# Two cross attentions of a decoder: query products in three fp32r parts, tokens turned one block earlier, GpSimd's root placed later

## What was changed

Tokens and query weights are each split in a part rounded to fp32r and the rest (rounding on ScalarE, subtraction on GpSimd), and a query product is the sum of three fp32r products (rounded by rounded, rest by rounded, rounded by rest), six matmuls in place of two of float32. The context shares its room with xT, and the float32 weights share theirs with oT. The tokens of block n+3 are turned at the end of block n, where those of block n+2 were turned near its head. GpSimd's root of the variance moves out of outputs into a function of its own, called later in the block.

```diff
--- before.py
+++ after.py
@@ -906,7 +906,7 @@
 
     with ExitStack() as ctx:
         m = Room(nc, ctx, tag)
-        wq, wk = (m.sb(n, [P, 2, NQ * P]) for n in ("wq", "wk"))
+        wqh, wql = (m.sb(n, [P, 2, NQ * P], F32R) for n in ("wqh", "wql"))
         wv, wo = (m.sb(n, [P, 2, D]) for n in ("wv", "wo"))
         bq, bk = (m.sb(n, [P, NQ]) for n in ("bq", "bk"))
         bqs, bks = (m.sb(n, [P, NQ]) for n in ("bqs", "bks"))
@@ -914,7 +914,6 @@
         bo = m.sb("bo", [P, D])
         ident = m.sb("ident", [P, P])
         sel0, sel17 = (m.sb(n, [P, 1]) for n in ("sel0", "sel17"))
-        cx = m.sb("cx", [TK, B, D])
         cxT = m.sb("cxT", [P, 2, B * TK])
         mraw = m.sb("mraw", [P, B * TK // 4], mybir.dt.int32)
         mbias = m.sb("mbias", [P, B, TK])
@@ -923,6 +922,10 @@
         kblk = m.sb("kblk", [P, NQ, B, NQ, TK], F32R)
         vP = m.sb("vP", [TK, B, H, R])
         xT = m.sb("xT", [P, 2, BT])
+        xh, xl = (m.sb(n, [P, 2, BT], F32R) for n in ("xh", "xl"))
+
+
+        cx = xT[0:TK, :, :].rearrange("p a b -> p (a b)").rearrange("p (b c) -> p b c", c=D)
         qF = m.sb("qF", [P, 3, NQ, BT])
         qR = m.sb("qR", [P, 2, NQ, BT], F32R)
         nmx = m.sb("nmx", [P, 4, H])
@@ -932,6 +935,7 @@
         inv = m.sb("inv", [P, BT // R])
         oC = m.sb("oC", [P, BT])
         oT = m.sb("oT", [P, 2, 2, BT])
+        wq, wk = oT[:, 0, :, :], oT[:, 1, :, :]
         xb = m.sb("xb", [P, 2, 2, D])
         res = m.sb("res", [P, 2, 2, D])
         bst = m.sb("bst", [P, 2, 2, 6])
@@ -944,7 +948,7 @@
         psS = m.ps("psS", [P, NQ, 512])
         psO = m.ps("psO", [P, 512])
         psM = m.ps("psM", [P, RB, 512])
-        names = ("cst", "cstv", "x", "cx", "wk", "wq", "wv", "wo", "mi", "m0", "m1", "m2", "k", "kf", "kb", "qr", "qm", "s",
+        names = ("cst", "cstv", "x", "cx", "wk", "wq", "wv", "wo", "wh", "wl", "xh", "xl", "mi", "m0", "m1", "m2", "k", "kf", "kb", "qr", "qm", "s",
                  "ex", "pv", "tk", "dv", "ot", "xb", "var", "pl", "rstd", "y")
         sems = {n: m.sem(n) for n in names}
         block = ctx.enter_context(nc.Block())
@@ -982,6 +986,15 @@
                 w.eng.tensor_copy(mb[:, :], psM[0:TK, k, 0:B * P:P]).then_inc(sems[f"m{k}"], 1)
             w.inc(f"m{k}")
             came["mask"] = (f"m{k}", w.at(f"m{k}"))
+
+        def split_weights(w):
+
+            if w.on("scalar"):
+                w.wait("wq", 16)
+                w.eng.activation(wqh[:, :, :], wq, ACT.Copy).then_inc(sems["wh"], 1)
+            if w.on("gpsimd"):
+                w.wait("wh", 1)
+                w.eng.tensor_tensor(wql[:, :, :], wq, wqh[:, :, :].bitcast(F32), ALU.subtract).then_inc(sems["wl"], 1)
 
         def keys(w):
             if w.on("tensor"):
@@ -1048,22 +1061,30 @@
                                                X[:, 4 * n + 2 * half + tt, cc * P:(cc + 1) * P], ident[:, :])
                 last.then_inc(sems["mi"], 1)
             w.inc("mi")
+            cols = slice(half * 256, (half + 1) * 256)
             if w.on("scalar"):
                 w.wait("mi", w.at("mi"))
-                w.eng.activation(xT[:, :, half * 256:(half + 1) * 256], psM[:, k, :].rearrange("p (a b) -> p a b", a=2), ACT.Copy)\
-                    .then_inc(sems[f"m{k}"], 1)
+                w.wait("xl", w.at("xl", 1))
+                w.eng.activation(xT[:, :, cols], psM[:, k, :].rearrange("p (a b) -> p a b", a=2), ACT.Copy).then_inc(sems["xh"], 1)
+                w.eng.activation(xh[:, :, cols], psM[:, k, :].rearrange("p (a b) -> p a b", a=2), ACT.Copy).then_inc(sems[f"m{k}"], 1)
+            w.inc("xh")
             w.inc(f"m{k}")
-            came["x", half] = (f"m{k}", w.at(f"m{k}"))
+            if w.on("gpsimd"):
+                w.wait("xh", w.at("xh"))
+                w.wait(f"m{k}", w.at(f"m{k}"))
+                w.eng.tensor_tensor(xl[:, :, cols], xT[:, :, cols], xh[:, :, cols].bitcast(F32), ALU.subtract).then_inc(sems["xl"], 1)
+            w.inc("xl")
 
         def queries(w, n, c):
             k = bank(w)
             if w.on("tensor"):
-                w.wait("wq", 16)
-                for half in range(2):
-                    w.wait(*came["x", half])
+                w.wait("wl", 1)
+                w.wait("xl", w.at("xl"))
                 w.wait(f"m{k}", w.at(f"m{k}"))
-                for cc in range(2):
-                    last = w.eng.matmul(psM[:, k, :], wq[:, cc, c * P:(c + 1) * P], xT[:, cc, :], start=cc == 0, stop=cc == 1)
+                for i, (wp, xp) in enumerate(((wqh, xh), (wql, xh), (wqh, xl))):
+                    for cc in range(2):
+                        last = w.eng.matmul(psM[:, k, :], wp[:, cc, c * P:(c + 1) * P], xp[:, cc, :],
+                                            start=i == 0 and cc == 0, stop=i == 2 and cc == 1)
                 last.then_inc(sems["mi"], 1)
             w.inc("mi")
             if w.on("scalar"):
@@ -1208,10 +1229,12 @@
                 w.inc("dv")
             w.inc(f"m{k}")
             w.inc("var")
+
+        def root(w, n, half):
             if w.on("gpsimd"):
                 if n or half:
                     w.wait("y", w.at("y"))
-                w.wait("var", w.at("var"))
+                w.wait("var", 2 * n + half + 1)
                 w.link(w.eng.tensor_tensor(rstd[:, half, 0, :], mv[:, half, :, 1], eps[:, :], ALU.add), "pl")
                 w.link(w.eng.tensor_tensor(rstd[:, half, 1, :], rstd[:, half, 0, :], mhalf[:, :], ALU.pow), "pl")
                 w.link(w.eng.tensor_tensor(rstd[:, half, 2, :], mv[:, half, :, 0], rstd[:, half, 1, :], ALU.mult), "pl")
@@ -1288,13 +1311,17 @@
                     queries(w, n + 2, c)
 
             def turn(half):
-                if n + 2 < NB:
-                    turn_x(w, n + 2, half)
+                if n + 3 < NB:
+                    turn_x(w, n + 3, half)
 
             def put(half):
                 if n:
                     outputs(w, n - 1, half)
 
+            def roots(half):
+                if n:
+                    root(w, n - 1, half)
+
             def norm(half):
                 if n:
                     normed(w, n - 1, half)
@@ -1305,12 +1332,10 @@
 
             big((0, 0))
             put(0)
-            big((0, 1))
-            turn(0)
-            big((0, 2))
+            big((0, 1), (0, 2))
             scores(w, n, 1)
             big((0, 3))
-            turn(1)
+            roots(0)
             big((1, 0), (1, 1))
             also(0)
             values(w, n, 0)
@@ -1325,6 +1350,7 @@
             values(w, n, 1)
             big((2, 3), (3, 0))
             put(1)
+            roots(1)
             big((3, 1), (3, 2))
             scores(w, n, 3)
             big((3, 3))
@@ -1336,14 +1362,17 @@
             add_bias(w, n, 1)
             ask(2)
             ask(3)
+            turn(0)
             also(3)
             values(w, n, 3)
             if n + 1 < NB:
                 scores(w, n + 1, 0)
+            turn(1)
 
         def walk(w):
             for cc in range(2):
                 turn_context(w, cc)
+            split_weights(w)
             keys(w)
             for half in range(2):
                 turn_x(w, 0, half)
@@ -1365,6 +1394,8 @@
             scores(w, 0, 0)
             for c in range(2, NQ):
                 queries(w, 1, c)
+            for half in range(2):
+                turn_x(w, 2, half)
             for n in range(NB):
                 block_of(w, n)
             if hall is not None:
@@ -1372,6 +1403,7 @@
                 hall.load(w, 0)
             for half in range(2):
                 outputs(w, NB - 1, half)
+                root(w, NB - 1, half)
             for half in range(2):
                 normed(w, NB - 1, half)
             if hall is not None:
@@ -1380,8 +1412,8 @@
 
         @block.sync
         def _(eng):
-            eng.dma_start(cx[:, :, :], kv.rearrange("b k c -> k b c")).then_inc(sems["cx"], 16)
-            eng.dma_start(wk[:, :, :], w_k.rearrange("(a p) o -> p a o", p=P)).then_inc(sems["wk"], 16)
+            eng.dma_start(cx, kv.rearrange("b k c -> k b c")).then_inc(sems["cx"], 16)
+            eng.dma_start(wk, w_k.rearrange("(a p) o -> p a o", p=P)).then_inc(sems["wk"], 16)
             if y is not None:
                 eng.dma_start(X[:, 0:4, :], y.rearrange("(t p) c -> p t c", p=P)[:, 0:4, :]).then_inc(sems["x"], 16)
             eng.dma_start(wv[:, :, :], w_v.rearrange("(a p) o -> p a o", p=P)).then_inc(sems["wv"], 16)
@@ -1432,7 +1464,7 @@
                 eng.dma_start(t[:, :], src).then_inc(sems["wk"], 16)
             if mask is not None:
                 eng.dma_start(mraw[:, :], mask.partition_broadcast(P)).then_inc(sems["wk"], 16)
-            eng.dma_start(wq[:, :, :], w_q.rearrange("(a p) o -> p a o", p=P)).then_inc(sems["wq"], 16)
+            eng.dma_start(wq, w_q.rearrange("(a p) o -> p a o", p=P)).then_inc(sems["wq"], 16)
             eng.dma_start(wo[:, :, :], w_o.rearrange("(a p) o -> p a o", p=P)).then_inc(sems["wo"], 16)
```

## The computation

```python
# x: (4, 1024, 256), ctx: (4, 77, 256), 16 heads of 16
Q = (x @ Wq + bq).reshape(4, 1024, 16, 16).transpose(0, 2, 1, 3)
K, V = the same of ctx @ Wk + bk, ctx @ Wv + bv
attn = einsum('bhqd,bhkd->bhqk', Q, K) * 16 ** -0.5
attn = where(mask, -inf, attn)            # the first layer only
attn = softmax(attn)
out = einsum('bhqk,bhkd->bhqd', attn, V).transpose(0, 2, 1, 3).reshape(4, 1024, 256)
x = layernorm(x + out @ Wo + bo)
```

## The kernel as it stood

| | us |
|---|---|
| kernel, median of 3 | 2987.51 (2986.95 to 2991.91) |
| profiled execution | 2996.25, span 2994.5 |
| TensorE matmul busy | 2639.8 (88%) |
| VectorE / ScalarE / GpSimd busy | 1699.4 / 1175.7 / 1574.1 |
| first cross attention, about | 1765 to 2045 |
| second, about | 2560 to 2836 |
| L1066, query products on TensorE | 120.3 busy |
| L1053, copy of turned tokens on ScalarE, 128x512 | 0.591 each |
| L1092, largest scores on VectorE, 128x308 | 0.467 each |
| L1137, exponential on ScalarE, 77x2048 | 1.964 each |

### Its profile

How to read it: one execution, slowest core, us unless ns; L and a number is a source line. 1 busy time by engine, 2 the same in 40 slices (tenths; PEclk the granted TensorE clock), 3 DMA queues, 4 the chain that set the end, 5 groups by cost and what they waited for, 6 DMA issues and landing times. The chain is left out here.

```text
span 2994.5 us, 43256 instructions
## 1 busy us (share of the span) xinstructions
PE 2639.8 (88%) x11953; PEld 1603.3 (54%) x11953; DVE 1699.4 (57%) x3404; ACT 1175.7 (39%) x1644; POOL 1574.1 (53%) x1309
## 2 busy tenths in 40 slices
PE   7999999999999999999999968882796588788696
PEld 5666666666666666666666533432474244343254
DVE  5665665656666665665666634663234555468743
ACT  3443444444444444444444324541222334344234
POOL 3666766767766677676777731224333313222343
PEclk8999999999999999999999979996898599899798
DMA  6554455554556445455554320003894100000233
GB/s 174 115 130 111 105 121 114 120 116 110 113 114 135 108 111 120 106 121 114 122 115 106 68 82 9 2 2 116 334 339 144 45 0 1 30 2 9 49 124 91
DMA packets 407008, 303.17 MB, mean 101 GB/s; under 512 B 293559, under 2 KB 338911, under 8 KB 401791
## 3 DMA queue, kind: packets, MB, share of 16 engines
q1 hardware_dynamic: 390734, 231.17, 32.9%
q0 software_dynamic: 12224, 64.71, 6.1%
q10 hardware_dynamic: 3952, 6.08, 0.6%
HBM read 187.04 MB, written 94.39 MB: 94 GB/s over the span
## 5 line engine op out<-in xcount | busy, mean ns | idle before, releaser
L655 POOL TENSOR_TENSOR a_total<-a_total,a_pr 128x1024 f32<-128x1024 f32 x384 | 914.0, 2380 | 55.9 <-ACT a_pr L639 35.1
L639 ACT ACTIVATE a_pr<-a_psS 128x1024 f32<-128x1024 f32 x512 | 525.3, 1027 | 670.3 <-PE a_psS L627 666.5
L584 DVE TENSOR_REDUCE a_nmax<-a_psX 128x1 f32<-128x512 f32 x1024 | 695.4, 688 | 157.4 <-PE a_psX L579 155.8
L667 PE MATMUL a_psO<-a_pr,a_vd 128*64 128x512 f32 x2048 | 481.8, 602 | 0.0
L579 PE MATMUL a_psX<-a_kA,a_qA 128*128 128x512 f32 x1024 | 413.1, 405 | 25.6 <-issue 12.6
L655 POOL TENSOR_TENSOR a_total<-a_pr 128x1024 f32<-128x1024 f32 x64 | 153.5, 2399 | 482.0 <-ACT a_pr L639 482.0
L627 PE MATMUL a_psS<-a_qA,a_kA 128*128 128x512 f32 x1024 | 338.9, 412 | 2.7 <-DVE a_nT L600 1.4
L627 PE MATMUL a_psS<-a_qB,a_kB 128*128 128x512 f32 x1024 | 321.2, 395 | 0.0
L667 PEld LDWEIGHTS a_psO<-a_pr,a_vd 128*64 128x64 f32 x2048 | 129.9, 136 | 236.5 <-issue 179.3
L579 PEld LDWEIGHTS a_psX<-a_kA,a_qA 128*128 128x128 f32 x1024 | 194.0, 190 | 105.8 <-issue 35.9
L627 PEld LDWEIGHTS a_psS<-a_qA,a_kA 128*128 128x128 f32 x1024 | 180.9, 189 | 123.1 <-issue 90.1
(11 more groups left out here) (390 smaller groups left out, 4344.7 us busy)
## 6 DMA issues: line engine op xcount, KB each, us to landing
a_qA<-a_qhi SPq DMA_DIRECT2D x124, 256.0 KB
a_vd<-a_vg SPq DMA_DIRECT2D x128, 128.0 KB
a_kA<-a_khi SPq DMA_DIRECT2D x62, 256.0 KB
a_kA<-a_klo SPq DMA_DIRECT2D x62, 256.0 KB
a_kB<-a_khi SPq DMA_DIRECT2D x62, 256.0 KB
a_qB<-a_qlo SPq DMA_DIRECT2D x62, 256.0 KB
a_qhi<-a_ph SPq DMA_DIRECT2D x120, 128.0 KB, 3.1
a_qlo<-a_pl SPq DMA_DIRECT2D x120, 128.0 KB, 2.9
```

Of the source, the lines that this page charges most:

```text
L584: w.eng.tensor_reduce(nmax[:, half, u:u + 1], psX[:, half, :], AX.X, ALU.max, negate=True)\
L639: w.eng.activation(pr[:, n, :], psS[:, half, :, :].rearrange("p a b -> p (a b)"), ACT.Exp, scale=SCALE)\
L655: w.eng.tensor_tensor(total[:, buf, :], first, pr[:, n, :], ALU.add).then_inc(sems["ad"], 1)
L667: last = w.eng.matmul(psO[q * HD:(q + 1) * HD, :], vd[:, b, kc, :], pr[:, n, q * 512:(q + 1) * 512], start=kc == 0, stop=kc == KC - 1)
```

## Timing with the edit

Change in run time: -0.25%.

Over ten runs of each, the kernel before has a median of 2991.08 us (2986.95 to 2995.41) and the changed kernel 2984.59 us (2979.87 to 2987.69). The ratio is 0.9975, interval 0.9966 to 0.9983: faster by 0.2 to 0.3%, 6.5 us by the medians where about 20 were forecast. The profiled spans are 2994.5 and 2985.2 us; the profiled execution of the kernel before (2996.25 us) lies above all ten of its timed runs.

The account below looks back on a forecast made before the run. The prediction took TensorE to bound both cross attentions. Its terms, -20 (products), -4 and -5 (turning), +4 (maxima), +2 (VectorE-heavy blocks), +5 (starts), sum to -18 us: 2968 us, range 2955 to 2981.

Parts of the forecast that it names:

- An fp32r product of six matmuls saves 0.32 us over two float32 ones: Query products on TensorE: 1.72 us each in float32, 1.40 us as six fp32r matmuls, so 0.32 us less.
- Times 64 products, 20 us: All 64 query products on TensorE, taken to set the pace: 0.32 us saved on each, 20 us in all.
- The start costs 2 to 3 us a stage: First queries wait for a second ScalarE copy and a GpSimd subtraction, keys for weight rounding: 5 us for two stages.
- GpSimd has room: Inside the blocks, GpSimd and ScalarE get more work but have room; GpSimd's moved rests bring nothing to perhaps 2 us.
- The moved turns are worth some 0.4 us a block net: Turning in the blocks: 4 us saved on queries' waits, 5 us at block ends, against 4 us of new waits.
- the wait for oT: At a block's end, turns fill part of outputs' 1.04 us wait: about 0.4 us a block, 5 us in all.
- The new wait for maxima: At a block's head, five maxima nearly together behind VectorE's statistics, sharing three banks: 0.2 to 0.4 us a block, 4 us.
- VectorE-heavy blocks cannot shrink as far, 2 us: In the second attention's VectorE-heavy blocks, the block cannot shrink as far as elsewhere: 2 us lost.
- The strongest way to the other side: Late turn's bank freed behind ScalarE work, bunched maxima waiting for VectorE: 1.5 to 2 us a block, about 2992 us.

## Review

### Why the prediction was wrong in size

The direction was right, and the size was not: from 2987.5 us, the median of three runs, 2968 was forecast, with a range up to 2981; over ten runs the kernel before took 2991.08 us and the changed one 2984.59. The main cause is that the splitting's gain, which was priced for all 64 query products, was paid in full only in the steady blocks, and two costs took it back: a slower start of each cross attention, and a longer VectorE operation on the path in every steady block. Two numbers show it: the moved turns alone, with the queries left in float32, took 2984.65 us, as much as the whole change; and the changed kernel with only block 0's queries put back to float32 took 2976.2 us.

- **An fp32r product of six matmuls saves 0.32 us over two float32 ones: right, where TensorE is never kept waiting.** With the moves alone a block took 27.16 us, with the split on top and GpSimd's subtraction held back 25.88: 1.28 us for four products.
- **Times 64 products, 20 us: the step that failed.** Sixteen of them lie at the starts. The first four of each attention took 7.2 us where float32 took 6.5, because TensorE had stood 3.9 and 3.6 us and then ran at a granted clock of 0.57 in the first: 0.7 us lost where 1.3 were priced as saved, twice. Of the next four, in the second attention, two saved nothing, as the wait for the DMA of the maxima behind them grew from 0.60 to 1.36 us. Put on top of the moves, the split brought 7.2 us in the eight steady blocks and cost 8.5 at the starts (7.4 against the kernel before).
- **The start costs 2 to 3 us a stage: too low.** From the first turn of the context to the turn of block 0's maxima it took 3.9 and 3.5 us more. The wait ahead of the first queries grew by 3.0 and 2.7 us, the upper end of the forecast: it counted one subtraction of 1.3 us, and two stood one behind the other, 3.0 us together in the first attention. The rest is the lower clock behind that wait, which was not priced, and that each later turn there also keeps its PSUM bank for a second copy on ScalarE. With block 0's queries in float32, 3.7 and 2.6 us came back at the starts.
- **GpSimd has room: right by its busy time, wrong by what it does to VectorE.** Its new subtraction ran beside VectorE's multiplication of the last values by their inverse sums, which became 0.78 us where it had been 0.42, on the chain that the outputs wait for. Held back until that chain was done, the block fell from 26.23 to 25.88 us. The forecast had no such term; it is about 0.35 us a block, 2.9 us over the eight steady blocks. The trace before had the sign of it: the same product took 0.86 us there beside GpSimd's bias sum, and 0.42 alone.
- **The moved turns are worth some 0.4 us a block net: near.** The moves alone gave 0.59 (27.75 to 27.16), and the wait for oT fell from 1.04 to 0.64 us as forecast. The new wait for maxima was 0.66 us, above the 0.2 to 0.4 that was forecast, and the savings beside it larger too.
- **VectorE-heavy blocks cannot shrink as far, 2 us: not separated.** The block in the second attention with most of the choice of rows went from 30.33 to 31.35 us, while the four ahead of it lost 1.3 to 1.4 each. But 5.1 us of it ran at a granted clock of 0.66, where the same work took 3.7 us at full clock with the subtraction held back (the block then took 30.32). The block behind it lost 2.1 us, with a mean clock of 0.86 where it had been 0.75. How much of either is VectorE's limit, no run shows.

From block to block the steps are 27.75 - 0.59 for the moves - 1.28 for the products + 0.35 for the longer VectorE product = 26.23 us. Each is the difference of two measured blocks, so that they add up says nothing; that the products' 1.28 is four times the forecast 0.32 does. The two stages lost 8.3 and 6.5 us from the first outputs on, gave 3.9 and 3.5 back at the start, gained 2.7 and 0.4 between the two, and came out 10.5 us shorter together. Some of this is the clock: in the stretch of the 2.7 us its mean was 0.88 before and 0.91 after. The kernel as a whole was 6.5 us faster by its medians. The 4 us between the two figures are not explained; the stages between the two cross attentions, which the change does not touch, took 534.4 to 541.2 us in the six profiled executions.

The strongest way to the other side was given as bunched maxima and late banks that would cost 1.5 to 2 us a block. The maxima did wait, 0.67 us, once a block; the rest of it did not come.

### What to carry to other kernels

A cheaper form of an operation is priced by its place: count how many of its uses lie where the engine is never kept waiting, and give the ones at a stage's start a price of their own, since there the preparation (rounding, subtracting) stands ahead of the first use. When work goes to GpSimd, look at which VectorE operation will run beside it, and place it beside transposes or reductions from PSUM and not beside one with two SBUF inputs on the path; where the old kernel already has such a pair, its trace gives the price. Before a difference between two blocks is given a cause, compare their granted clocks: here 1.0 and 1.3 us looked like an edit's gain and came with the clock. And a split that needs three steps on two other engines wants its input turned a good while ahead: with the turn close ahead of its use the same split made this kernel 1% slower.

### What the runs showed of the hardware

- A VectorE multiplication of two SBUF tensors (128x256) took 0.42 us alone and 0.78 us when a GpSimd subtraction of two SBUF tensors had started 0.76 us ahead of it; it ended 0.27 us behind GpSimd's. With the subtraction after it, it took 0.42 us again. In the kernel before, the same product took 0.86 us beside GpSimd's bias sum. The transposition beside the same subtraction kept its 0.72 us, and two reductions of maxima from PSUM beside one kept their 0.86. The Trainium skill, "SBUF — State Buffer", section "SBUF: two separate sides", says that VectorE with two SBUF inputs and GpSimd take a shared pair of ports by an exclusive lock for a whole instruction; the trace agrees, as VectorE's product ended only behind GpSimd's 1.27 us.
- A wait of 2.06 us on TensorE, in a block with some shorter ones, was followed by 8.4 us at a granted clock of 0.59; the same wait one block earlier, in the same execution, was followed by none, and the block kept a clock of 1.00. In the kernel that had the turns close ahead of the queries the fall cost 2.7 us a block (30.9 where 28.20 was measured at full clock), more than the wait itself. A wait of 1.29 us, too, was followed by 5.08 us at 0.66 in the changed kernel, and by 3.72 us at 1.00 for the same work where the subtraction came later.
- Busy time went the other way than time: the query products' groups sum to 129.6 us after and 120.3 before, while four products took 1.28 us less.
